# Attention look-ups with a bf16 one-hot and a table of bf16 parts

### What is the reference?

```python
h = (x @ W).reshape(n, HEADS, OUT_C)
a1 = jnp.sum(h * attn_l, axis=-1)
a2 = jnp.sum(h * attn_r, axis=-1)
e = a1[src] + a2[dst]
e = jax.nn.leaky_relu(e, negative_slope=NEG_SLOPE)
seg_max = jax.ops.segment_max(e, dst, num_segments=n)
seg_max = jnp.where(jnp.isfinite(seg_max), seg_max, 0.0)
ex = jnp.exp(e - seg_max[dst])
denom = jax.ops.segment_sum(ex, dst, num_segments=n)
alpha = ex / denom[dst]
message = h[src] * alpha[:, :, None]
out = jax.ops.segment_sum(message, dst, num_segments=n)
...
```

### Which lines change?

The one-hot for the look-up is bf16. Instead of VectorE's one comparison, ScalarE makes it from the spread node numbers in two passes: the square of the difference, then Relu(1 - square). The table that it looks up in has five bf16 columns for a head: the running maximum in two parts and `a2` in three, so 40 columns; VectorE adds the parts after the look-up. The running maximum is now kept without `a2` and rounded to the sum of its two parts; `a2` is added where it is used. The table `split` and the numbers `here` are made once ahead of the loop.

```diff
@@ -937,6 +937,8 @@
 
 
     A2 = 2 * HEADS
+    PARTS = 5
+    LW = HEADS * PARTS
     GH = G * HEADS
     with ExitStack() as c:
         sem = c.enter_context(semaphores(nc, "ga_"))
@@ -944,12 +946,17 @@
         ring = sb("ring", [P, R * G, HROW])
         flags = sb("flags", [GH, 2 * G * P], BF16)
         hot = sb("hot", [P, U, G, P])
-        hot_t = sb("hot_t", [P, 2, GE])
+        hot_t = sb("hot_t", [P, 2, GE], BF16)
         sta = sb("sta", [P, G, HEADS])
         scan = sb("scan", [GH, P])
+        apart = sb("apart", [P, GE])
+        here = sb("here", [P, z.NCH * P])
         ends = sb("ends", [P, G, HEADS])
         red = sb("red", [P, HEADS])
         both = sb("both", [P, 2, 2, G + 1, HEADS])
+        own = sb("own", [P, HEADS])
+        theirs = sb("theirs", [P, G, HEADS])
+        split = sb("split", [P, z.NB * HEADS * PARTS], BF16)
         bent = sb("bent", [P, 2, G + 1, HEADS])
         arg = sb("arg", [P, 2, G + 1, HEADS])
         msg = sb("msg", [P, 2, G, MROW])
@@ -967,7 +974,7 @@
             sem(x) for x in ("shifts", "args", "weights", "messages", "summed"))
         psQ_v = psI[:, 2 * P:2 * P + GH].rearrange("p (j h) -> p j h", j=G)
         psX_v = psX[:, 0:GH].rearrange("p (j h) -> p j h", j=G)
-        psL_v = psX[:, 2 * P:2 * P + G * A2].rearrange("p (j a) -> p j a", j=G)
+        psL_v = psX[:, P:P + G * LW].rearrange("p (j h a) -> p j h a", j=G, a=PARTS)
         w = psW[:, 0:2 * (G + 1) * HEADS].rearrange("p (u j h) -> p u j h", u=2, j=G + 1)
         iota = psN[:, 0:P].unsqueeze(1).to_broadcast([P, G, P])
         with nc.Block() as block:
@@ -975,7 +982,19 @@
             def _(v):
 
                 rows = k.a12[:].rearrange("p (b a) -> p b a", a=A2)
-                v.tensor_scalar(rows[:, :, 0:HEADS], rows[:, :, HEADS:], k.least[:, 0:1], None, ALU.add)
+                left = apart[:, 0:z.NB * HEADS].rearrange("p (b h) -> p b h", h=HEADS)
+                parts = split[:].rearrange("p (b h a) -> p b h a", h=HEADS, a=PARTS)
+                v.tensor_scalar(rows[:, :, 0:HEADS], rows[:, :, HEADS:], 0.0, k.least[:, 0:1], ALU.mult, ALU.add)
+                v.tensor_copy(parts[:, :, :, 2], rows[:, :, HEADS:])
+                v.drain()
+                v.tensor_copy(parts[:, :, :, 0], rows[:, :, 0:HEADS])
+                v.tensor_tensor(left, rows[:, :, HEADS:], parts[:, :, :, 2], ALU.subtract)
+                v.drain()
+                v.tensor_tensor(parts[:, :, :, 1], rows[:, :, 0:HEADS], parts[:, :, :, 0], ALU.subtract)
+                v.tensor_copy(parts[:, :, :, 3], left)
+                v.drain()
+                v.tensor_tensor(parts[:, :, :, 4], left, parts[:, :, :, 3], ALU.subtract)
+                v.tensor_scalar(here[:], k.pair_node[:], k.place[:, 0:1], -1.0, ALU.add, ALU.mult)
         numbers(nc, k, sem, psN)
         with nc.Block() as block:
             report_groups(nc, z, block, k, gathered, ready, room, messages, BASE - 1, flags, flagged)
@@ -987,6 +1006,7 @@
             @block.scalar
             def _(act):
                 act.sem_inc(weights, BASE - 2)
+                act.sem_inc(spent, BASE - 3)
 
                 def step(t, u, group):
                     early = isinstance(t, int)
@@ -1003,6 +1023,14 @@
                     act.nop()
                     act.activation(sta[:], ring[:, ds(slot(group), G), HC1:HROW], ACT.Identity, bias=k.least[:, 1:2]
                                    ).then_inc(staged, 1)
+                    if not early or t + 3 >= 0:
+
+                        act.wait_ge(spread, now)
+                        act.nop()
+                        act.activation(apart[:], psB[:], ACT.Square, bias=here[:, ds(t + 3, 1)])
+                        act.drain()
+                        act.activation(hot_t[:, (u + 3) % 2, :], apart[:], ACT.Relu, bias=k.ones[:, 0:1], scale=-1.0
+                                       ).then_inc(spent, 1)
                 most = z.NGT - 1
                 for t in range(-5, U):
                     step(t, t % U, one_of(act, k.pair_group, t + 5, most))
@@ -1039,8 +1067,8 @@
 
                         pe.wait_ge(shifts, now)
                         for j in range(G):
-                            pe.matmul(psL_v[:, j, :], hot_t[:, u % 2, j * P:(j + 1) * P],
-                                      k.a12[:, ds(block_no(2) * A2, A2)], start=True, stop=True)
+                            pe.matmul(psL_v[:, j, :, :], hot_t[:, u % 2, j * P:(j + 1) * P],
+                                      split[:, ds(block_no(2) * LW, LW)], start=True, stop=True)
                     if n3:
 
                         pe.wait_ge(marked, now)
@@ -1075,7 +1103,6 @@
                 v.sem_inc(scanned, BASE - 5)
                 v.sem_inc(args, BASE - 2)
                 v.sem_inc(messages, BASE - 1)
-                v.sem_inc(spent, BASE - 3)
 
                 def fade(t, u, b):
 
@@ -1093,37 +1120,47 @@
                     n0, n1, n2, n3 = (not early or t + q >= 0 for q in (0, 1, 2, 3))
                     before = not early or t >= 1
                     s1, s2 = (u + 1) % 2, u % 2
+                    if n1:
+                        mine = k.a12[:, ds(block_no(1) * A2, A2)]
+                        halves = split[:, ds(block_no(1) * LW, LW)].rearrange("p (h a) -> p h a", a=PARTS)
                     if n2:
                         tops = k.a12[:, ds(block_no(2) * A2, A2)]
+                        pieces = split[:, ds(block_no(2) * LW, LW)].rearrange("p (h a) -> p h a", a=PARTS)
 
                     v.wait_ge(turned, now)
                     if n3:
                         v.tensor_tensor(ends[:], psQ_v, k.last[:, ds(group(3) * G, G)].unsqueeze(2).to_broadcast(
                             [P, G, HEADS]), ALU.mult)
                     if n1:
-                        v.tensor_tensor(both[:, s1, 0, 0:G, :], ring[:, ds(slot(group(1)), G), HC1:HROW],
-                                        psL_v[:, :, HEADS:], ALU.add)
-                        v.tensor_copy(both[:, s1, 1, 0:G, :], psL_v[:, :, 0:HEADS])
+                        v.tensor_reduce(theirs[:], psL_v[:, :, :, 2:], AX.X, ALU.add)
+                        v.tensor_reduce(both[:, s1, 1, 0:G, :], psL_v, AX.X, ALU.add)
+                        v.tensor_tensor(mine[:, 0:HEADS], halves[:, :, 0], halves[:, :, 1], ALU.add)
                     if n2:
                         v.tensor_reduce(red[:], psX_v.rearrange("p j h -> p h j"), AX.X, ALU.max)
+                    v.drain()
+
+                    if n1:
+                        v.tensor_tensor(both[:, s1, 0, 0:G, :], ring[:, ds(slot(group(1)), G), HC1:HROW], theirs[:],
+                                        ALU.add)
+                        v.tensor_tensor(both[:, s1, 1, G, :], mine[:, 0:HEADS], mine[:, HEADS:], ALU.add)
+                    if n2:
+                        v.scalar_tensor_tensor(own[:], red[:], k.least[:, 0:1], tops[:, 0:HEADS], ALU.add, ALU.max)
+                        v.tensor_tensor(both[:, s2, 0, G, :], tops[:, 0:HEADS], tops[:, HEADS:], ALU.add)
+                    if before:
+                        fade(t - 1, u + 1, block_no(-1))
                     v.drain()
 
                     if n1:
                         v.scalar_tensor_tensor(bent[:], both[:, s1, :, :, :], SLOPE, both[:, s1, :, :, :], ALU.mult,
                                                ALU.max)
                     if n2:
-                        v.scalar_tensor_tensor(both[:, s2, 1, G, :], red[:], k.least[:, 0:1], tops[:, HEADS:], ALU.add,
-                                               ALU.add)
-                    if before:
-                        fade(t - 1, u + 1, block_no(-1))
-                    v.drain()
-
+                        v.tensor_copy(pieces[:, :, 0], own[:])
+                    v.drain()
+
+                    if n2:
+                        v.tensor_tensor(pieces[:, :, 1], own[:], pieces[:, :, 0], ALU.subtract).then_inc(shifts, 1)
                     if n1:
                         v.tensor_tensor(arg[:, s1, :, :], bent[:, 0, :, :], bent[:, 1, :, :], ALU.subtract).then_inc(args, 1)
-                    if n2:
-                        v.tensor_tensor(both[:, s2, 0, G, :], tops[:, 0:HEADS], both[:, s2, 1, G, :], ALU.min)
-                        v.tensor_tensor(tops[:, 0:HEADS], tops[:, 0:HEADS], both[:, s2, 1, G, :], ALU.max
-                                        ).then_inc(shifts, 1)
                     if n0:
                         v.wait_ge(summed, now)
                     if n3:
@@ -1146,10 +1183,6 @@
                             w[:, s1, 0:G, :].unsqueeze(3).to_broadcast([P, G, HEADS, HW]), MOST,
                             ring[:, ds(slot(g), G), 0:HC1].rearrange("p j (h w) -> p j h w", w=HW),
                             ALU.min, ALU.mult).then_inc(messages, 1)
-                    if n3:
-                        v.wait_ge(spread, now)
-                        v.tensor_scalar(hot_t[:, (u + 3) % 2, :], psB[:], k.pair_node[:, ds(t + 3, 1)], k.place[:, 0:1],
```

(1 more changed line is left out.)

### What did one profiled run look like?

One profiled execution on the slowest core, in us unless ns is written; L12 is line 12 of the kernel. 1 busy time (PEld: TensorE's weight loads), 2 busy tenths in 40 slices (PEclk: granted clock), 3 DMA queues, 4 the chain that ended last, 5 costly groups with the idle time before them and its releaser, 6 DMA issues. The chain is left out here.

```text
span 9659.2 us, 112470 instructions
## 1 busy us (share of the span) xinstructions
PE 7076.2 (73%) x30828; PEld 5309.2 (55%) x30829; DVE 4194.5 (43%) x8331; ACT 1100.2 (11%) x2687; POOL 3463.0 (36%) x3656
## 2 busy tenths in 40 slices
PE   2684888888878787875964999857767666676674
PEld 1563666666666676663642444435555555555553
DVE  3312555555555565563235111344444444444533
ACT  0351000000000000002431222200000000000121
POOL 0003444444444444423130000045555555555233
PEclk9876777777777777776987999967777777777688
DMA  4002222222222222223231222122222222222234
GB/s 147 22 0 73 68 70 68 67 68 68 66 69 61 67 70 66 66 59 105 82 89 56 104 104 104 72 64 83 82 81 82 78 78 75 79 82 81 56 120 123
DMA packets 323308, 737.78 MB, mean 76 GB/s; under 512 B 86054, under 2 KB 188232, under 8 KB 309896
## 3 DMA queue, kind: packets, MB, share of 16 engines
q0 software_dynamic: 174720, 490.64, 18.2%
q1 hardware_dynamic: 148488, 246.18, 7.2%
HBM read 555.75 MB, written 195.47 MB: 78 GB/s over the span
## 5 line engine op out<-in xcount | busy, mean ns | idle before, releaser
L824 POOL DMA_INDIRECT ga_ring<-h_dram,src_at x1624 | 1539.8, 948 | 2678.8 <-issue 1366.2
L824 POOL DMA_INDIRECT rg_ring<-y_dram,src_at x1624 | 1538.8, 948 | 2377.6 <-ACTq L1205 1269.1
L1021 PE MATMUL ga_psS<-ga_msg,ga_hot 128*128 128x280 f32 x4032 | 1498.1, 527 | 195.3 <-issue 186.9
L1224 PE MATMUL rg_psS<-rg_ring,rg_hot_w 128*128 x4032 | 1218.5, 464 | 237.4 <-issue 234.4
L1021 PEld LDWEIGHTS ga_psS<-ga_msg,ga_hot 128*128 128x128 f32 x4032 | 1012.7, 258 | 594.3 <-issue 329.4
L1224 PEld LDWEIGHTS rg_psS<-rg_ring,rg_hot_w 128*128 128x128 f32 x4032 | 946.0, 239 | 553.2 <-issue 375.7
L1042 PE MATMUL ga_psX<-a,ga_hot_t 128*128 x4064 | 583.2, 286 | 326.1 <-DVE a L1125 280.8
L1042 PEld LDWEIGHTS ga_psX<-a,ga_hot_t 128*128 128x128 f32 x4064 | 591.0, 225 | 406.6 <-issue 380.1
L1229 PE MATMUL rg_psL<-rg_share,rg_hot_t 128*128 x4064 | 525.0, 260 | 356.5 <-issue 355.6
L1229 PEld LDWEIGHTS rg_psL<-rg_share,rg_hot_t 128*128 128x128 f32 x4064 | 550.3, 202 | 333.3 <-issue 318.4
L1267 DVE TENSOR_TENSOR rg_picked<-rg_psL,rg_rel 128x128 f32<-128x128 f32 x253 | 73.6, 291 | 1422.4 <-DMA y_dram<-rr_y 1114.4
(11 more groups left out here) (305 smaller groups left out, 8290.4 us busy)
## 6 DMA issues: line engine op xcount, KB each, us to landing
y_dram<-rr_y SPq DMA_DIRECT2D x98, 1024.0 KB
f_x<-xg_dram SPq DMA_DIRECT2D x224, 128.0 KB
yg_dram<-f_y SPq DMA_DIRECT2D x224, 128.0 KB
ga_ring<-h_dram,src_at POOLq DMA_INDIRECT x1624
rg_ring<-y_dram,src_at POOLq DMA_INDIRECT x1624
xg_dram<-x SPq DMA_DIRECT2D x2, 6272.0 KB, 33.1
f_w<-L_ffn_W SPq DMA_DIRECT2D x16, 512.0 KB
h_dram<-at_row SPq DMA_DIRECT2D x49, 136.0 KB
```

Source lines behind the costliest of these rows:

```text
L824: p.indirect_dma_start(ring[:, (g % R) * G + j, :], None, table, bass.IndirectOffsetOnAxis(ap=rows[:, g * G + j:g * G + j + 1], axis=0)).t ...
L1021: o = pe.matmul(psS[:, u % 2, 0:MROW], hot[:, u, j, :], msg[:, u % 2, j, :], start=j == 0, stop=j == G - 1)
L1224: o = pe.matmul(psS[:, u % 2, 0:C], hot_w[:, u % 2, j, :], rows[:, j, :], start=j == 0, stop=j == G - 1)
```

### How long did it take before?

| | |
|---|---|
| median of 3 runs | 9654.71 us |
| profiled execution, its own time | 9661.22 us |
| its span in the trace | 9659.2 us |
| TensorE busy | 7076.2 us (73%) |
| VectorE busy | 4194.5 us (43%) |
| ScalarE busy | 1100.2 us (11%) |
| GpSimd busy | 3463.0 us (36%) |
| mean granted TensorE clock | 0.782 |
| attention loop, first to last start of VectorE's first instruction in a step (L1101) | 862.3 to 4299.4 us, 255 times |

### What was expected?

The prediction took TensorE to bound the attention loop: 9654.7 us, less 300 us for look-ups, plus 50 us for a longer instruction stream at the loop's turns, gives about 9405 us, 8 times in 10 between 9300 and 9540 us.

### Did it help?

Run time went up by 1.1%.

The changed kernel took 9787.86 us (median of 10 runs, 9752.77 to 9834.56) against 9675.87 us for the kernel before, run beside it: a ratio of 1.0113, 95% interval 1.009 to 1.0136. It is about 110 us slower, outside the predicted range and on the other side.

The account below looks back on a forecast made before the run.

Parts of the forecast that it names:

- TensorE sets the pace: Attention loop: TensorE, busy 418.81 us in 500 us, its passes following without a gap within a step, bounds the loop.
- At least 0.85 us saved on the look-ups, about 1.2 us in the mean: TensorE's look-ups: eight bf16 passes replace sixteen f32 ones; mean 1.2 us a step, 300 us over 253 steps.
- VectorE's standstill belongs to the turn of the loop, 63 times: Turn of the attention loop: VectorE stands still there, 1069.1 us before its first instruction; TensorE waits 3.90 us for the maximum.
- The 1329 ns of one-hot that VectorE no longer makes pay for its later maximum: Turn of the loop: removing VectorE's 1329 ns one-hot ahead of it offsets the maximum leaving about 1.2 us later.
- The rise itself: VectorE's step: three more instructions and two wider reductions make the maximum leave about 1.2 us later after its start.
- ScalarE's two passes for the one-hot are hidden: ScalarE: the one-hot takes two passes, estimated at 2.5 us, hidden because the result is wanted a step later.
- The slower side: Turn of the loop: standstill grows 6 us a turn against 4.8 us saved, about 9730 us; slower by over 0.5%: 0.07.
- the longer instruction stream: Turn of the loop: VectorE's added instructions cost 0.8 us in each of 63 turns, 50 us in all.

### Why was the prediction wrong?

**The main cause.** The attention loop alternates between gathering rows of `h` and working on them, and some microseconds into a gather TensorE falls behind: its signals come late, most of them when the gather is about over. In the changed kernel 94 of 229 signals to VectorE came over 1 us behind the modelled end of their matmul, by 12.9 us in the mean. With the gathers left out, every late signal went, the kernel before fell from 9665 to 8689 us, and the same change then saved 424 us (8689 to 8265 us). With the gathers, the time that TensorE saves is waited out at the next one, and what counts whole is the way from the end of a gather to the next: TensorE's late signal, VectorE's step to the finished messages, room in the ring, the buffer that the rows are gathered into. The change made that way longer, 7.72 us in the median in place of 6.55 us. With VectorE's old, shorter sequence put back and the rest of the change kept, the kernel took 9641.1 us, 0.9977 of the kernel before (0.995 to 1.0004); with the longer one 9787.86 us, 1.0113 of it. So VectorE's longer chain costs about 136 us, each run against the kernel before of its own series (9665.13 and 9675.87 us). All the rest of the change brings some 24 us, little that is clear of the noise, and the sum is the 112 us that the changed kernel is slower.

**"TensorE sets the pace."** This is the step that failed: TensorE was held to be the path of the loop, so that what it saves in a step would come off the time. It was read from TensorE's 418.81 busy us in 500 us and from a step whose passes follow one another without a gap. The first says nothing of what ends a step that has a standstill in it. The second holds for the step that was read, not for the sums right behind it: their sixteen passes, which take 5.63 us elsewhere, are spread over 14.56 us by gaps during a gather. With the bf16 look-ups alone, TensorE's busy time in that window fell by 98.5 us and the kernel took 9660.73 us, a ratio of 1.0002 (0.9968 to 1.0036).

**At least 0.85 us saved on the look-ups, about 1.2 us in the mean.** The mechanism was right and the size nearly so: the eight bf16 passes take 0.52 us where sixteen f32 passes took 1.70 us, 1.18 us less, and 0.44 us after a standstill where they took 3.59 us. Only the place was wrong: from the step without delays 1.04 us went (9.70 to 8.66 us), to the delays 1.46 us were added (3.87 to 5.33 us per step). Of the gathers, 90 were of two groups and 5 of one, where it had been 65 and 61; that faster steps ask for the second group while the first is being gathered fits this, and wasn't tried by itself.

**VectorE's standstill belongs to the turn of the loop, 63 times.** The standstill ahead of VectorE's first instruction in a step was counted 84 times before and 100 times after, and in the changed kernel it comes about equally often (22 to 25 times, of those over 4.5 us) ahead of each of the four steps of a loop body. The trace said so ahead of the change: the transposes that VectorE waits for stood 14 us earlier on TensorE, the idle time was put down to "remote", which is no engine of the core, and GpSimd was issuing gathers in that stretch.

**The 1329 ns of one-hot that VectorE no longer makes pay for its later maximum.** They don't. They lay behind the messages, so ahead of the standstill, where VectorE waits anyway; the added instructions lie behind it, where the next gather waits for them. The rise itself was well guessed, at 1.2 us: from its restart to the signal of the maximum VectorE takes 3.0 us (1813.40 to 1816.42) in place of 2.0 us (1821.43 to 1823.46).

**ScalarE's two passes for the one-hot are hidden.** Right: they take 1109 and 1152 ns, against an estimate of 2.5 us for both, and the bf16 look-ups with ScalarE's one-hot and VectorE's old sequence (9641.1 us) are no slower than with VectorE's one-hot (9660.73 us).

**The slower side.** The way named for it was a standstill at the turn of the loop that grows with VectorE's instructions by more than the look-ups save. It came near in its time (9730 us) and in the engine, but not in the mechanism: the standstill isn't at the turn. Nor does the longer instruction stream, for which 50 us were charged, show at VectorE's first instruction with gathers: the idle time that follows no signal there ("issue") went from 77.5 to 11.0 us. Without gathers it does show, 85.1 us in 63 turns.

What stays open is how a gather holds TensorE back. With 32 bytes for an edge in place of 1088 the kernel took 1.0109 of the kernel before, as with whole rows, so it isn't the bytes; the making of the descriptors and the number of packets weren't told apart. TensorE's own sums come with gaps during gathers (172.0 us of idle time ahead of them in 2900 us, none without gathers), so at least in part its work is late and not only its signals; for the transposes that VectorE waits for the trace has a modelled end and can't tell.

### What carries over to other kernels?

An engine that was busy 84% of a stretch didn't set the pace here, because its signals came late. So look at what an idle engine waits for, whether that work had long been done by the trace, and what else was under way until the wait ended. In a loop that gathers, works, and frees room for the next gather, cut the way from the end of one gather to the start of the next; here a saving beside that way was waited out, and what was added on it counted at every alternation.

### What did the runs show of the hardware that was not expected?

- TensorE falls behind while GpSimd issues gathers, and TensorE alone does: in the changed kernel 94 of 229 `turned` signals came 12.9 us (mean) after the modelled end of their matmul, and none of the 135 prompt ones fell inside a burst of gather packets; none of 611 recorded signals of VectorE's messages and scans and of ScalarE's copies was over 1 us late. Cutting the rows to a thirty-fourth left the standstills (100 either way); leaving the gathers out removed all late signals.
- Without gathers the change gave back TensorE's clock as well: over the same 500 us the granted clock was 0.87 before and 0.95 after (with gathers 0.74 and 0.72). The windows view of the sums that follow the maxima reads, without gathers, for the kernel before:

```profile
1805.30:1807.00 1.70, 1.70 (x5) 1.19 (x5) 0.38 (x3) 0.58 (x2) 0.00 (x0) 0.53 0.00 0
1807.00:1808.80 1.80, 1.80 (x10) 1.34 (x9) 1.55 (x3) 0.00 (x0) 0.00 (x0) 1.00 0.00 0
```

and for the kernel after:

```profile
1815.40:1819.10 3.70, 3.70 (x17) 2.95 (x17) 2.92 (x16) 0.42 (x2) 0.00 (x0) 1.00 0.00 0
```

  TensorE was busy throughout in both. After the thirty-two narrow f32 passes of look-ups and maxima the granted clock of the kernel before is near its lower level (0.53, 1.2 GHz) for part of the sums, which take 5.63 us; after eight bf16 and sixteen f32 passes it stays at 1.00 (2.4 GHz) in the step shown, and the sums take 3.94 us. Not in every step: in the one just before it, after waits of 0.50 and 0.88 us in TensorE, the clock was 0.50 early in the sums (1807.4 to 1809.0 us), which took 5.37 us. In the mean over the loop a pass of the sums fell from 491 to 429 ns. That goes with a median step that fell by 2.3 us without gathers, more than the look-ups' own 1.18 us.
